# The first stage centres rows only; the root goes into ScalarE's scale and GpSimd's mask product, and no engine loops

**Profile.** How to read it: one execution, slowest core, us unless ns; L and a number is a source line. 1 busy time by engine, 2 the same in 40 slices (tenths; PEclk the granted TensorE clock), 3 DMA queues, 4 the chain that set the end, 5 groups by cost and what they waited for, 6 DMA issues and landing times. The chain is left out here.

```text
span 890.9 us, 15179 instructions
## 1 busy us (share of the span) xinstructions
PE 693.5 (78%) x4374; PEld 486.2 (55%) x4374; DVE 668.1 (75%) x1651; ACT 508.1 (57%) x955; POOL 527.1 (59%) x356
## 2 busy tenths in 40 slices
PE   1877777777777754867899889988677778999995
PEld 0433333333333334867777778777455544687874
DVE  3687877777777840049999989988999984587874
ACT  2456556556556542756687778777454442555552
POOL 2389889988898970036777778777777740000000
PEclk9999999999999996999999999999888898999998
DMA  5158778787787998967999999998788978788833
GB/s 144 47 149 232 218 214 236 222 220 216 213 232 216 308 333 274 380 238 285 373 302 385 411 390 315 409 384 336 257 295 306 319 260 281 328 307 303 311 149 144
DMA packets 185865, 243.74 MB, mean 274 GB/s; under 512 B 6988, under 2 KB 138316, under 8 KB 178124
## 3 DMA queue, kind: packets, MB, share of 16 engines
q1 hardware_dynamic: 184908, 242.31, 80.5%
q10 hardware_dynamic: 896, 0.69, 0.3%
HBM read 142.32 MB, written 100.66 MB: 273 GB/s over the span
## 5 line engine op out<-in xcount | busy, mean ns | idle before, releaser
L662 PE MATMUL psum<-w_proj,rows_turned 64*128 64x320 f32 x1024 | 189.0, 473 | 44.1 <-ACT rows_turned L626 16.3
L662 PEld LDWEIGHTS psum<-w_proj,rows_turned 64*128 64x128 f32 x1024 | 85.4, 188 | 125.9 <-issue 37.5
L612 ACT ACTIVATE two_gates<-psum 128x384 f32<-128x384 f32 x176 | 83.3, 494 | 88.0 <-PE psum L662 87.6
L1116 PE MATMUL psum<-wide 128*128 128x128 f32 x832 | 99.5, 279 | 20.4 <-ACT wide L1207 20.4
L1116 PEld LDWEIGHTS psum<-wide 128*128 128x128 f32 x832 | 97.3, 196 | 21.2 <-issue 21.0
L1431 POOL TENSOR_TENSOR centred<-big,small 128x512 f32<-128x512 f32 x64 | 65.4, 1043 | 73.5 <-DVE small L1335 73.5
L967 ACT ACTIVATE squares<-psum 128x128 f32<-128x128 f32 x280 | 70.8, 278 | 61.0 <-PE psum L947 60.2
L947 PE MATMUL psum<-squares,v_t 128*128 128x128 f32 x560 | 100.3, 299 | 3.0 <-DVE squares L1019 1.0
L1420 POOL TENSOR_TENSOR x_centred<-x,small 128x1024 f32<-128x1024 f32 x32 | 60.9, 1903 | 63.6 <-DVE small L1317 63.6
L947 PEld LDWEIGHTS psum<-squares,v_t 128*128 128x128 f32 x560 | 73.8, 188 | 28.3 <-ACT squares L967 17.7
L1158 PEld LDWEIGHTS psum<-w_out,turned 128*128 128x128 f32 x512 | 63.0, 198 | 47.0 <-ACT turned L1228 46.4
(11 more groups left out here) (147 smaller groups left out, 1547.9 us busy)
## 6 DMA issues: line engine op xcount, KB each, us to landing
x_in<-in_x SPq DMA_DIRECT2D x64, 512.0 KB, 6.2
pair<-ab_scratch SPq DMA_DIRECT2D x26, 1024.0 KB, 9.5
wide<-ab_scratch SPq DMA_DIRECT2D x22, 1024.0 KB, 11.6
x_in<-g_scratch SPq DMA_DIRECT2D x32, 512.0 KB, 7.0
x_scratch<-x SPq DMA_DIRECT2D x32, 512.0 KB, 7.7
wx_scratch<-wide SPq DMA_DIRECT2D x30, 512.0 KB, 10.0
g_scratch<-two_gates SPq DMA_DIRECT2D x22, 512.0 KB, 6.8
ab_scratch<-x SPq DMA_DIRECT2D x11, 1024.0 KB, 6.2
```

Source lines behind the costliest of these rows:

```text
L612: act.activation(gates[u % 3][:, r, :].rearrange("p (t g) -> p t g", t=2), psum[:].rearrange("p a b -> p (a b)")[:, bank * 512:(bank + 2) ...
L662: last = pe.matmul(psum[:, bank + par, 0:PROJ], rows_turned[rows, u % 2, r, :], w_proj[rows, weight_places[par]], start=True, stop=True)
L1116: last = pe.matmul(psum[:, q, c * P:(c + 1) * P], a_rows[:, q, 2 * c + par, :], b_ring[s][:, 4 * q + c, par], start=par == 0, stop=par == 1)
```

**Starting point.**

| | before |
|---|---|
| time, median of 3 (us) | 889.33 (888.08 to 890.66) |
| profiled execution: its own time (us) | 892.76 |
| its span (us) | 890.9 |
| mean granted TensorE clock, share of full speed | 0.959 |
| busy of the span (us): TensorE, VectorE, ScalarE, GpSimd | 693.5, 668.1, 508.1, 527.1 |
| instructions in the profile | 15179 |
| 512 KB load of `x_in`: median us from issue to landing | 6.2 |
| HBM rate over the span (GB/s) | 273 |

**Reference program.**

```python
# x: (1, 256, 256, 64) float32
xn = _ln_c(x)                                    # (x - mean) / sqrt(var + 1e-6) over the 64 channels
z = layer_norm(xn, ln_pair_g, ln_pair_b)         # again over the channels, eps 1e-5
A = sigmoid(z @ gate1_w + gate1_b) * (z @ linear1_w + linear1_b) * mask
B = sigmoid(z @ gate2_w + gate2_b) * (z @ linear2_w + linear2_b) * mask
G = sigmoid(z @ gate_w + gate_b)
vals = einsum('bikc,bjkc->bijc', A, B)
x = x + G * (layer_norm(vals, ln_out_g, ln_out_b) @ out_w + out_b) * mask
t = x as (1, 65536, 64) tokens
t = t + ffn(_ln_t(t))                            # batch norm of t @ W.T, then y = sigmoid(wx_t + y @ V.T) step by step
return t as x
```

**Change tried.** VectorE now takes mean and sum of squares of each 64-channel group with `bn_stats` on pairs of groups. GpSimd subtracts the mean from 63 of 64 channels, into one of three buffers, and the 64th column gets the standard deviation from VectorE; these unscaled rows are turned and projected. The root is the per-partition `scale` of the sigmoid, now one activation for each of the two halves of a row, and is multiplied into the mask that GpSimd applies to the products. The squares on ScalarE and GpSimd's product with the root are gone. The weights are prepared ahead of body 2 instead of body 3. The loops of all stages ahead of the recurrence are written out. The diff, cut:

```diff
@@ -322,25 +322,27 @@
...
-        sums, guess, sums2, var, root, work = (small[:, 2 * n:2 * n + 2, :] for n in range(6))
-        negmean = small[:, 12:14, :]
-        var_a, once_a, twice_a, minus_mean_of = (psum[:, 7, n * GRP:(n + 1) * GRP] for n in range(4))
-
-
+        guess, work = small[:, 0, :], small[:, 1, :]
+        stats = small[:, 2:8, :].rearrange("p a b -> p (a b)").rearrange("p (s r f) -> p s r f", s=2, f=6)
+        moments = small[:, 2:8, :].rearrange("p a b -> p (a b)").rearrange("p (s g f) -> p s g f", s=2, f=3)
+        root = small[:, 8:11, :]
+        masked_root = small[:, 11:14, :].rearrange("p s (t r) -> p s t r", t=2)
+        var_a, once_a, twice_a, root_a = (psum[:, 7, n * GRP:(n + 1) * GRP] for n in range(4))
+
+
+        rows_centred = [centred[:, 0, :], centred[:, 1, :], normed[:, 0, :]]
...
@@ -438,14 +440,7 @@
         def over_blocks(eng, body, before={}):
-            for u in range(UP):
-                if u in before:
-                    before[u](eng)
-                body(0, u)
-            with eng.Fori(1, NB // UP) as it:
-                for u in range(UP):
-                    body(it, u)
-            for it in range(NB // UP, BODIES):
+            for it in range(BODIES):
...
+                def statistics(it, u, r):
                     if exists(it, u, UP, NB):
                         b = UP * it + u
+                        if r == 0:
+                            dve.wait_ge(x_ld[u], 16 * it + 16)
+
+                            at_least(dve, centred_ready, b - 1)
+                        dve.bn_stats(stats[:, u % 2, r, :], x_in[:, u % XS, r * P:(r + 1) * P].rearrange(
+                            "p (t c) -> p c t", t=2)).then_inc(stats_done, 1)
+
+                def deviation(it, u, first, last):
+
                     if exists(it, u, UP, NB):
-                        s = u % 2
                         if first == 0:
-                            dve.wait_ge(chain, CH * b + 2)
-
-                            at_least(dve, normed_ready, b - 1)
-                            dve.tensor_scalar(var_a, sums2[:, s, :], (1 + EPS) / C * V_SCALE, EPS * EPS_Z * V_SCALE, ALU.mult,
-                                              ALU.add).then_inc(chain, 1)
-                        rsqrt_in_psum(dve, chain, CH * b + 3, var_a, once_a, twice_a, work[:, s, :], guess[:, 0, :],
-                                      root[:, s, :], max(first, 1), last)
-
+                            dve.wait_ge(stats_done, ROWS * b + ROWS)
+                            at_least(dve, chain, CH * b)
+                            dve.tensor_scalar(var_a, moments[:, u % 2, :, 2], (1 + EPS) / C * V_SCALE, EPS * EPS_Z * V_SCALE,
+                                              ALU.mult, ALU.add).then_inc(chain, 1)
+                        if last == 9:
+                            at_least(dve, root_masked, b)
+                        rsqrt_in_psum(dve, chain, CH * b + 1, var_a, once_a, twice_a, work, guess, root_a, max(first, 1), last)
+
+                def keep_root(it, u):
+
                     if exists(it, u, UP, NB):
                         b = UP * it + u
+                        dve.wait_ge(chain, CH * b + 10)
+
+                        at_least(dve, gates_rows, ROWS * (b - 2))
+                        dve.tensor_copy(root[:, u % 3, :], root_a).then_inc(chain, 1)
+
+                def mask_root(it, u):
+
                     if exists(it, u, UP, NB):
+                        b = UP * it + u
+
+                        if isinstance(b, int) and b == 0:
+                            dve.wait_ge(weights_ready, 1)
+                        dve.wait_ge(chain, CH * b + 10)
+                        at_least(dve, masked, 2 * (b - 2))
+                        dve.tensor_tensor(masked_root[:, u % 3], root_a.rearrange("p (r t) -> p t r", t=2),
+                                          mask_k[:, :, bass.ds(ROWS * b, ROWS)], ALU.mult).then_inc(root_masked, 1)
+
+                def deviation_column(it, u):
+
+                    if exists(it, u, UP, NB):
+                        b = UP * it + u
+                        dve.wait_ge(chain, CH * b + 11)
+
+                        at_least(dve, turn_done, 2 * (b - 2))
+                        dve.scalar_tensor_tensor(out=groups(rows_centred[u % 3])[:, :, C - 1], in0=var_a, scalar=1 / V_SCALE,
+                                                 in1=root[:, u % 3, :], op0=ALU.mult, op1=ALU.mult).then_inc(chain, 1)
...
+                    it1, u1 = lag(it, u, 1, UP)
                     for r in range(ROWS):
                         gate_row(it, u, r)
-                        for step in rows[r]:
-                            step()
-                    d(9)
-                over_blocks(dve, body, {0: clear, 2: apply_gains, 3: keep_weights})
+                        if r == 0:
+                            mask_root(*lag(it, u, 2, UP))
+                            deviation(it1, u1, 9, 9)
+                        if r == 1:
+                            keep_root(it1, u1)
+                        if r == 2:
+                            deviation_column(it1, u1)
+                        if r < 4:
+                            statistics(it, u, 2 * r)
+                            statistics(it, u, 2 * r + 1)
+                        if r == 4:
+                            deviation(it, u, 0, 1)
+                        if r == 5:
+                            deviation(it, u, 2, 3)
+                        if r == 6:
+                            deviation(it, u, 4, 5)
+                        if r == 7:
+                            deviation(it, u, 6, 8)
+                over_blocks(dve, body, {0: clear, 2: weights})
             @block.gpsimd
@@ -566,9 +582,9 @@
                     if exists(it, u, UP, NB):
                         b = UP * it + u
                         pool.wait_ge(lin_rows, ROWS * b + ROWS)
-                        pool.sem_inc(taken, 1)
+                        pool.wait_ge(root_masked, b + 1)
                         half = staged_flat[u % 3][:, part * 1024:(part + 1) * 1024].rearrange("p (x t r) -> p x t r", t=2, r=ROWS)
-                        mask = mask_k[:, :, bass.ds(ROWS * b, ROWS)].unsqueeze(1).broadcast_to([P, 8 * CG, 2, ROWS])
+                        mask = masked_root[:, u % 3].unsqueeze(1).broadcast_to([P, 8 * CG, 2, ROWS])
                         pool.tensor_tensor(half, half, mask, ALU.mult).then_inc(masked, 1)
...
@@ -576,21 +592,13 @@
                     it, u = it0, u0
                     if exists(it, u, UP, NB):
                         b = UP * it + u
-                        pool.wait_ge(mean_ready, b + 1)
-
-                        at_least(pool, normed_ready, b - 1)
-                        pool.tensor_tensor(groups(centred[:, u % 2, :]), groups(x_in[:, u % XS, :]),
-                                           spread_over(negmean[:, u % 2, :]), ALU.add).then_inc(centred_ready, 1)
+                        pool.wait_ge(stats_done, ROWS * b + ROWS)
+
+                        at_least(pool, turn_done, 2 * (b - 2))
+                        pool.tensor_tensor(groups(rows_centred[u % 3])[:, :, 0:C - 1],
+                                           groups(x_in[:, u % XS, :])[:, :, 0:C - 1],
+                                           spread_over(moments[:, u % 2, :, 1], C - 1), ALU.subtract).then_inc(centred_ready, 1)
                     mask_products(it0, u0, 1)
-                    it, u = lag(it0, u0, 1, UP)
-                    if exists(it, u, UP, NB):
-                        b = UP * it + u
-                        s = u % 2
-                        pool.wait_ge(chain, CH * b + CH)
-
-                        at_least(pool, turn_done, 2 * b - 2)
-                        pool.tensor_tensor(groups(normed[:, s, :])[:, :, 0:C - 1], groups(centred[:, s, :])[:, :, 0:C - 1],
-                                           spread_over(root[:, s, :], C - 1), ALU.mult).then_inc(normed_ready, 1)
                 over_blocks(pool, body)
...
@@ -605,14 +613,16 @@
                         act.wait_ge(g_st[u2], 16 * it2 + 16)
                         act.wait_ge(lin_rows, ROWS * b - 2 * ROWS)
+                    if r0 == 0:
+                        act.wait_ge(chain, CH * b + 11)
                     for r in range(r0, r1):
                         bank = 2 * ((ROWS * u + r) % RING)
                         act.wait_ge(proj_rows, ROWS * b + r + 1)
-
-                        act.activation(gates[u % 3][:, r, :].rearrange("p (t g) -> p t g", t=2),
-                                       psum[:].rearrange("p a b -> p (a b)")[:, bank * 512:(bank + 2) * 512 + 4 * C].rearrange(
-                                           "p (t x) -> p t x", t=2)[:, :, 0:GATES],
-                                       ACT.Sigmoid).then_inc(gates_rows, 1)
+                        for par in range(2):
+                            last = act.activation(gates[u % 3][:, r, par * GATES:(par + 1) * GATES],
```

(84 more changed lines are left out.)

1 line of the change is left out of this document (removed).

**Outcome.** Change in run time: -4.7%.

| | before | after |
|---|---|---|
| time, median (us) | 890.0 (888.1 to 892.6, 4 runs) | 847.8 (847.2 to 849.1, 4 runs) |
| profiled execution: span (us) | 890.9 | 845.9 |
| first projection of the first stage starts (us) | 31.28 | 27.59 |
| second stage's first matrix product starts (us) | 347.07 | 302.06 |
| from there to the end (us) | 543.8 | 543.8 |

The ratio of after to before is 0.953, 95% interval 0.950 to 0.955. By the two profiled executions, whose spans differ by 45.0 us where the medians differ by 42.2, all of it lies in the first stage: 3.7 us in an earlier start, and 41.3 us between the first projection and the second stage (315.8 us before, 274.5 us after). What follows takes 543.8 us in both, though its short loops are written out too.

The account below looks back on a forecast made before the run. GpSimd's root product was taken to hold first-stage blocks, then the load loop: 0.95 to 1 us by 32 blocks saves 32 us; start costs 3, loops return 1 to 2; 889 - 31 = 858 us, range 843 to 876.

Parts of the forecast that it names:

- GpSimd as the bound: First stage: GpSimd fullest, 44.9 of 50 us; without its 1.88 us root product it needs about 6.6 us a block.
- ScalarE "no limit": First stage: ScalarE loses 1.06 us squares and takes 0.1 to 0.2 us more a row for activations, so no limit.
- The estimate of the new activation: ScalarE, first stage: two activations of 192 columns at 0.35 us each, overlapping, for one of 384 at 0.49.
- VectorE's work: First stage: eight statistics of about 0.29 us replace four reduces of 0.68 us; work stays near 7.7 us, plus stalls.
- The new period: First-stage blocks: 8.4 to 8.5 us each instead of about 9.4 us.
- The loop through the loads of x: First stage: a later block's load, issued behind the second mask product, lands after 6.2 us; loop allows some 8.4 us.
- The start: Before the first stage's first projection: weights prepared ahead of body 2 delay it by about 3 us.
- The loops: Loops written out: they give back perhaps 1 to 2 us.

**Why the prediction was right in its direction and range, and wrong about the reason.**

The prediction was 858 us, between 843 and 876; the kernel took 847.8 us, ratio 0.953 (0.950 to 0.955), 42 us less than before. The place was right: all of the gain lies in the first stage, whose blocks follow one another in 7.78 us instead of 9.31 us, and everything behind it is as long as it was. That the number fell into the range is in part luck: the piece that was named as the reason was worth 2 to 4 us by itself, and most of the gain came from one piece that was taken for no limit and one that was not weighed.

**The main cause** is that the square left ScalarE's row of work. In the kernel before ScalarE did, for each block, gates, a copy, gates, a copy, a square of 1.06 us, and a last gate, in this order. The row projections share three pairs of PSUM banks, so a gate that is late holds VectorE's product, which holds TensorE three rows on. The timeline of the kernel before shows it (start, duration, line; L662 projection of two rows, L612 gates, L626 copy, L640 square, L536 product of gate and linear):

```profile
190.63 1.35 PE L662 MATMUL psum<-w_proj,rows_turned 64*128 64x320 f32 x8
...
191.48 0.49 ACT L612 ACTIVATE two_gates<-psum 128x384 f32<-128x384 f32 x1 [1.00 <-PE psum L662]
191.87 0.59 ACT L626 ACTIVATE rows_turned<-psum 128x512 f32<-128x512 f32 x1
...
192.35 1.06 ACT L640 ACTIVATE squares<-centred 128x1024 f32<-128x1024 f32 x1
...
193.30 0.49 ACT L612 ACTIVATE two_gates<-psum 128x384 f32<-128x384 f32 x1
...
193.82 0.60 DVE L536 TENSOR_TENSOR x_centred<-psum,two_gates 128x256 f32<-128x256 f32 x1 [1.20 <-ACT two_gates L612]
...
194.47 1.62 PE L662 MATMUL psum<-w_proj,rows_turned 64*128 64x320 f32 x8 [0.53 <-DVE x_centred L536]
```

TensorE has the projection of the last row ready at 191.98, but its gate starts at 193.30, behind the copy and the square. VectorE waits 1.20 us for the gate, and TensorE 0.53 us for VectorE's product. The square is also a link between blocks: it needs GpSimd's centring, which needs VectorE's mean, which VectorE takes between its own rows. In the kernel before this link was slack (ScalarE waited 0.5 us in 150 in front of the squares) and the square's length did the harm; once it was shortened the link closed. With the square alone put back into the kernel after, and read by nothing, the kernel took 891.3 us: the whole 42 us were gone, some 6 of them in blocks at a lower TensorE clock. With the square cut to 0.26 us in the kernel before and ScalarE's copies one row earlier it took 877.5 us, and ScalarE waited 1.2 us a block in front of the short square; with that short square moved behind the last gate, 867.5 us, so from this side square and order together gave 23 us. The square put back costs more than its removal gave, and no run shows why; with it ScalarE is 118.0 of 150 us busy, against 86.3 in the kernel before, as each row's gates take 0.73 us instead of 0.49. `bn_stats` gives both moments from the rows as loaded, so nothing has to be squared, and ScalarE's stream holds only gates and copies.

**Second, the order of the copies.** With only the old order put back into the kernel after, it took 867.0 us, 19 us more. The prediction did not weigh this step at all. Put back into the kernel after, the parts don't add up: the square alone costs 43 us, the order alone 19, both 45, so most of one is hidden behind the other. The order by itself was not tried in the kernel before.

**GpSimd as the bound** was the step that failed. The prediction named it the fullest engine (44.9 of 50 us) and took its 1.88 us product with the root for the piece whose going frees the block. With that product cut to 0.40 us in the kernel before, the kernel took 887.9 us instead of 890.0, ratio 0.995 (0.992 to 0.999). GpSimd had merely waited less than the others in a loop that ran through ScalarE. The section Identifying the Most-Contended Engine of Perfetto Trace Analysis, a page of the Trainium skill, says to take the engine with the highest occupancy as the most contended and to work on it first; here the measurement says otherwise, since GpSimd stood highest, at 89% (133 of 150 us), and its relief gave 2 to 4 us. The product matters once the square is out of the way: put back into the kernel after, read by nothing, it cost 10.5 us, at a period of 8.32 us with GpSimd never idle from 150 to 200 us.

**ScalarE "no limit".** The prediction took the square for 1.06 us of work on an engine that was 28.2 of 50 us busy, and saw no limit there. The sum of ScalarE's work was none; the square's place in front of a gate was. The estimate of the new activation was also low: 418 ns and not 0.35 us, two of them in 0.73 us. In the kernel after VectorE waits 4.2 us in 150 for such gates.

**VectorE's work** was sized well: 284 ns for a statistics instruction against an estimate of 0.29 us, and VectorE 44.7 of 50 us busy from 100 to 150 us.

**The new period** was given as 8.4 to 8.5 us and is 7.78. The loop through the loads of x, put at 8.4 us from a load that lands in 6.2 us, was the term that was too long. Loads in the stage land later, 7.4 us after issue at the median, but in the trace the loop spans two blocks: a mask product ends at 158.35, the load behind its store is issued at 158.94 and used by statistics from 166.53 to 169.6, and the mask product behind their centring ends at 173.9. That is 15.6 us for two blocks, 7.78 for one, with little to spare. From 100 to 250 us VectorE waits only 1.2 us for loads. Its wait in every block is for another link, that of the masked root:

```profile
158.45 0.17 DVE L518 TENSOR_TENSOR small<-psum,mask_k 128x16 f32<-128x16 f32 x1 [0.27 <-POOL x_normed L588]
...
158.75 0.48 DVE L484 BATCH_NORM_STATS2 small<-x_in 128x6 f32<-128x128 f32 x2
...
161.36 0.48 DVE L484 BATCH_NORM_STATS2 small<-x_in 128x6 f32<-128x128 f32 x2
```

VectorE's mask of the root waits until GpSimd has masked an earlier block (158.45), its statistics follow and end at 161.84, GpSimd centres from 161.91 and masks to 166.13, and the next mask of the root starts at 166.23, 7.78 us behind the last. One early block, from 35.07 to 42.41 us, took 7.34 us. That this loop sets the period was read from the trace and not tried with one more buffer; the loop of the loads, VectorE (90% busy), DMA (0.95) and GpSimd (83% busy) are all close behind, so what that buffer would give is open.

**The start.** The prediction saw the first projection of the stage 3 us later because the weights are prepared a body earlier. It came 3.7 us earlier (27.59 against 31.28 us): the loads of the vectors are also issued a body earlier, and the last of them lands before VectorE starts on the gains at 16.13 us instead of 20.81 us.

**The loops** were put at 1 to 2 us. Written out in the kernel before alone they gave 7.3 us (882.7 us; ratio 0.989, 0.983 to 0.996): 0.8 us at each turn of the loop, and 0.17 us in the blocks of 9.31 us between. The section Instruction fetch mechanics of Runtime: NRT & Kernel Launch, a page of the Trainium skill, says that a taken branch out of the prefetched window makes the engine wait for a fetch; the long interval where the loop turns, 10.14 us against 9.31, agrees with it, though no run shows the fetch itself. The 0.17 us in the other blocks does not stand at a branch, and its cause is open.

What remains of the sum: from the kernel before, square and copies out of the way gave 23 us, the loops 7, the earlier start 4, and GpSimd's product 10.5 in the kernel after. That makes 45 for a measured 42, but it proves little: the pieces come from different kernels, and the run that gave the 23 us lost up to 10 us in blocks at a lower TensorE clock. What the switch from four reduces to eight statistics does to VectorE, and what the third buffer and the earlier start of the transposes give, was not tried alone.

**What to carry to other kernels.**

The fullest engine need not be the bound while it still has idle time in every block (here some 0.5 us in front of each of two GpSimd instructions): follow one block round, through each engine's program order, until the chain closes on itself, and see whose wait has no slack. An instruction costs an in-order engine not only its length but its wait, and whatever stands behind it in the program waits too (1.2 us a block for a square of 0.26 us); a short operation with a late input belongs behind the work that feeds a tight ring of buffers, which here gave 10 us. To test a suspected engine, cut its work short and keep its waits: here that gave 2 to 4 us where the gain was 42.

**What the runs showed of the hardware.**

- Written-out loops shortened even the usual block inside a body by 0.17 us (9.31 to 9.14 us), beside the 0.8 us at the turn.
- TensorE's granted clock was not steady from one variant to the next in the same stretch of 100 to 250 us: 0.99 in the kernel before (112.5 us busy of 150), 1.00 in the kernel after (136.3 us busy), 0.89 with the square alone put back (122.2 us busy, some of it longer for the lower clock).
- In that last run TensorE stood idle for 2.11 us before 118.23 us; the clock was 1.00 (2.4 GHz) up to 119 us and 0.50 (1.2 GHz) from 120 to 126 us. The block from 123.21 us took 10.75 us, where blocks wholly at 1.00 took 9.26. So even in a stage held by a loop of waits the lower clock can cost time.
- `bn_stats` in float32 took 284 ns for 128 columns, as alternating groups of 64, and 686 ns for 512 in a row.
- Two sigmoids of 192 columns with a scale from a column took 0.73 us together, one of 384 with no scale 0.49 us.
